# Self-attention: v in a row of its own, the outputs turned in the row of q, VectorE's small work spread over four rows

## The edit

v of batch n + 1 is made in row 3 of batch n, behind the second turn, where it was made in row 0 of its own batch behind the scores. The outputs of batch n - 2 are turned back in row 1 ahead of the scores, where they were turned in row 3 behind them; they now wait for the copy of xt in place of the copy of k, and q waits for their scaling (`o_done`). On VectorE the copy of v comes first in row 0, the scaling of the outputs (`shares`) first in row 1 and the norm's statistics first in row 3, a batch earlier; GpSimd's sum moves from row 0 of the next batch to row 2.

```diff
@@ gpsimd
-                if c == 0 and inside(n - 3, C):
-                    m = n - 3
+                if c == 2 and inside(n - 2, C):
+                    m = n - 2
@@ vector
             def slot(g, r, n, c, inside):
+                if c == 0 and inside(n, C):
+                    keep_v(g, n)
                 if c == 1 and inside(n - 1, C):
                     invert(g, n - 1)
-                if c == 1 and inside(n - 3, C):
-                    norm.dve_stats(dve, g, n - 3)
+                if c == 1 and inside(n - 2, C):
+                    shares(g, n - 2)
+                if c == 3 and inside(n - 2, C):
+                    norm.dve_stats(dve, g, n - 2)
                 if c == 2 and inside(n - 3, C):
                     norm.dve_apply(dve, g, n - 3, lambda k: batch_of(g, n - 3)[:, :, k].rearrange("p a d -> p (a d)"))
                 for h in range(HEADS):
-                    if h == 2 and c == 0 and inside(n, C):
-                        keep_v(g, n)
-                    if h == 2 and c == 3 and inside(n - 2, C):
-                        shares(g, n - 2)
@@ tensor
             def q(g, n):
                 wait(pe, xt_done, g, n)
+                wait(pe, o_done, g, n - 4)
@@ tensor, turn_output
-            def turn_output(g, n, after_k, after_v):
+            def turn_output(g, n, after_x, after_v):
                 wait(pe, o_copied, g, n)
                 wait(pe, o_done, g, n - 1)
-                if after_k:
-                    wait(pe, k_done, g, n + 4)
+                if after_x:
+                    wait(pe, xt_done, g, n + 4)
@@ tensor, slot
+                if c == 1 and inside(n - 2, C):
+                    turn_output(g, n - 2, inside(n + 2, C), inside(n, C))
                 if inside(r + 2):
                     scores(g, r + 2)
-                if c == 0 and inside(n, C):
-                    v(g, n, inside(n + 1, C))
-                if c == 3 and inside(n - 2, C):
-                    turn_output(g, n - 2, inside(n + 2, C), inside(n, C))
                 if inside(r):
                     turn(g, r, 2)
                 if c < 3 and inside(n + 2, C):
                     (turn_x, q, k)[c](g, n + 2)
+                if c == 3 and inside(n + 1, C):
+                    v(g, n + 1, inside(n + 2, C))
```

## The computation

```python
B, N, D, H = 16, 512, 128, 4                   # HEAD_DIM = 32
qkv = (h @ W).reshape(B, N, 3, H, 32).transpose(2, 0, 3, 1, 4)
q, k, v = qkv
mask = jnp.where(adj == 0, -jnp.inf, 0.0)
scores = jnp.einsum('bhid,bhjd->bhij', q, k) / np.sqrt(32) + mask
attn = jax.nn.softmax(scores, axis=-1)
out = jnp.einsum('bhij,bhjd->bhid', attn, v)
out = out.transpose(0, 2, 1, 3).reshape(B, N, D)
x = layernorm(x + out)
```

## Baseline

| what | value |
| --- | --- |
| median of three runs | 1437.31 us |
| profiled execution, its own time | 1436.15 us |
| span of the profiled execution | 1434.3 us |
| TensorE (PE) busy, whole span | 1219.1 us, 85% |
| VectorE (DVE) busy | 897.9 us, 63% |
| ScalarE (ACT) busy | 661.7 us, 46% |
| GpSimd (POOL) busy | 317.9 us, 22% |
| 1100 to 1200 us: PE, DVE, ACT busy | 94.83, 72.66, 89.32 us of 100; granted PE clock 1.00 |

### One profiled run, no edit

How to read it: one execution, slowest core, us unless ns; L and a number is a source line. 1 busy time by engine, 2 the same in 40 slices (tenths; PEclk the granted TensorE clock), 3 DMA queues, 4 the chain that set the end, 5 groups by cost and what they waited for, 6 DMA issues and landing times. The chain is left out here.

```text
span 1434.3 us, 22488 instructions
## 1 busy us (share of the span) xinstructions
PE 1219.1 (85%) x6912; PEld 950.0 (66%) x6912; DVE 897.9 (63%) x2412; ACT 661.7 (46%) x1446; POOL 317.9 (22%) x366
## 2 busy tenths in 40 slices
PE   5799999999597998898899883695858999999995
PEld 3579888888485896797697683584725555555542
DVE  6813434343446677777867777636956678777775
ACT  2212020202024564554553652243228898898894
POOL 0044242511403112311411113222520011111112
PEclk9899999999878999999999887798769999999998
DMA  6010000000200000000000001100000000000001
GB/s 189 0 30 23 8 22 7 22 7 0 86 1 1 1 1 0 0 0 0 0 0 0 1 1 37 47 0 1 0 0 1 2 16 15 7 15 15 8 16 30
DMA packets 25512, 21.94 MB, mean 15 GB/s; under 512 B 2406, under 2 KB 20332, under 8 KB 25324
## 3 DMA queue, kind: packets, MB, share of 16 engines
q1 hardware_dynamic: 25452, 21.20, 5.0%
HBM read 17.00 MB, written 4.19 MB: 15 GB/s over the span
## 5 line engine op out<-in xcount | busy, mean ns | idle before, releaser
L1719 DVE CUSTOM_DVE_ANT_0 t_prob<-t_banks,t_mask 128x512 f32<-128x512 f32 x256 | 167.9, 685 | 78.2 <-PE t_banks L1784 76.9
L1680 ACT ACTIVATE t_prob<-t_prob,t_low 128x512 f32<-128x512 f32 x256 | 185.2, 725 | 0.0
L919 ACT ACTIVATE d_gates<-d_banks,d_gate_bias 128x264 f32<-128x264 f32 (+2 forms) x312 | 161.6, 572 | 49.6 <-PE d_banks L100 39.4
L1792 PEld LDWEIGHTS t_banks<-ident,t_prob 128*128 128x128 f32 x1024 | 112.9, 141 | 107.9 <-issue 42.7
L1792 PE MATMUL t_banks<-ident,t_prob 128*128 128x128 f32 x1024 | 149.4, 279 | 11.9 <-DVE t_prob_turned L1728 10.7
L1688 ACT COPY t_prob_turned<-t_banks 128x512 f32<-128x512 f32 x192 | 111.5, 581 | 33.5 <-PE t_banks L1792 32.6
L149 DVE TENSOR_SCALAR x_all<-ln_sum,ln_mean_var,ln_rstd 128x128 f32 (+1 forms) x256 | 70.9, 340 | 36.0 <-POOL ln_rstd L141 35.7
L506 ACT CAST base_split<-ps_base 128x512 fp32r<-128x512 f32 x32 | 18.8, 588 | 157.5 <-PE ps_base L100 157.5
L98 PE MATMUL d_banks<-d_h_dozens,d_wih_split 128*128 128x264 f32 (+1 forms) x208 | 66.0, 317 | 15.9 <-DVE d_h_dozens L996 9.9
L925 ACT ACTIVATE d_gates<-d_state 128x512 f32<-128x512 f32 (+2 forms) x88 | 45.7, 519 | 72.7 <-DVE d_state L1024 43.0
L1784 PE MATMUL t_banks<-t_qk 32*128 32x512 f32 x512 | 73.9, 647 | 2.8 <-DVE t_low L1719 2.8
(11 more groups left out here) (344 smaller groups left out, 3282.9 us busy)
## 6 DMA issues: line engine op xcount, KB each, us to landing
x_all<-in_x SPq DMA_DIRECT2D x16, 256.0 KB, 5.6
xt<-in_xT SPq DMA_DIRECT2D x16, 256.0 KB, 2.6
out<-x_all SPq DMA_DIRECT2D x16, 256.0 KB, 2.3
s_adjt<-in_adjT SPq DMA_DIRECT2D x1, 1024.0 KB, 5.7
s_adj<-in_adj SPq DMA_DIRECT2D x1, 1024.0 KB, 8.0
d_at<-in_adjT SPq DMA_DIRECT2D x1, 1024.0 KB, 5.3
d_wih<-in_WihT SPq DMA_DIRECT2D x1, 1024.0 KB, 4.9
e_adj<-in_adj SPq DMA_DIRECT2D x1, 1024.0 KB, 5.6
```

Of the source, the lines that this page charges most:

```text
L919: act.activation(gates[:, k % 2, GATE[gate], 0:columns(k)], ps[:, n % RING, 0:columns(k)], ACT.Tanh, bias=gate_b[:, p - 1, GATE[gate]:GATE ...
L1680: act.activation(prob[:, r % RING, h], prob[:, r % RING, h], ACT.Exp, bias=low[:, r % RING, h:h + 1], scale=-1.0, accum_out=sums[:, r // C ...
L1719: dve.tensor_tensor_reduce(prob[:, r % RING, h], ps[:, S + h], mask[:, r % C], 1.0, -BIG, ALU.add, ALU.min, low[:, r % RING, h:h + 1]).the ...
L1792: last = pe.transpose(ps[:, T + h % 2, k * P:(k + 1) * P], prob[:, r % RING, h, k * P:(k + 1) * P], ident[:])
```

## Timing with the edit

The kernel now needs 1.2% less time.

The change makes the kernel faster: 1416.64 us (four runs, 1415.42 to 1422.22) against 1436.76 us (1431.28 to 1438.73). The ratio is 0.9875, with a 95% interval of 0.985 to 0.99.

The account below looks back on a forecast made before the run. The prediction took the matrix engine as the limit in self-attention. Saving 0.7 us a batch over 15 batches, 11 us, plus 5 us in the tail gave -16 us: 1421 us, range 1411 to 1431.

Parts of the forecast that it names:

- TensorE as the limit: Self-attention, 1240 to 1327 us, four batches: the matrix engine is idle for little more than two named waits.
- The cause of the second old wait: Third transposes of row 3 wait 1.9 us over four batches, because scaling the outputs delays VectorE's copy of the last head.
- The new wait for the copy of xt: Turned outputs, ahead of row 1's scores, wait for VectorE's last work in row 0; about 0.6 us is given back.
- The gain of a batch: Per self-attention batch of about 21.7 us: 1.3 us of waits go, 0.6 returns, 0.7 remains; 11 us over 15 batches.
- The tail: After the last scores: with scaling ahead of the norm, the last sum waits only for the last outputs, 5 us earlier.
- The sum of -16 us: Whole kernel: 11 us over 15 batches plus 5 us at the end, giving 1421 us.
- The other side: Rows 0 and 1 become one serial chain, late masks hold row 2's scores: 0.8 us more a batch, 1444 us; slower, chance 0.07.

## Review

### Why the prediction was right

The main cause of the gain: each batch lost 1.3 us of TensorE's time to two waits behind VectorE, 0.85 us of it in front of the turned x, because v was still in the one PSUM bank that all the small work shares, and 0.47 us for the copy of the last head, which came late behind the scaling of the outputs. The change removes both and puts one wait of 0.56 us, for the same bank, in their place, so that a batch takes 20.90 us in place of 21.75. Neither part does it alone: with v alone in row 3 the kernel took 1434.41 us, with the outputs alone in row 1 it took 1434.35 us, against 1435.91 us for the kernel before beside them; their ratios to it are 1.0003 and 0.9988, where both together gave 0.9875. Either half leaves two users of the bank close together in one row, and the wait is in that row (1.27 us in row 3 with v moved alone, 0.82 us in row 0 with the outputs moved alone).

Point by point:

- TensorE as the limit. Right: over eleven whole batches it was busy 224.57 of 239.27 us before and 223.52 of 229.92 after, and with the copy of xt put one mask earlier 222.88 of 223.17. In every kernel the change of the batch was the change of TensorE's waits to within about 0.2 us.
- The cause of the second old wait, forecast as the scaling delaying the copy of the last head. In part right: the rows of the kernel before below show the scaling and the copy in that order. But the wait stands in front of the second transposes of the row 0 that follows, not of the third ones of row 3 as the forecast had it, and the scaling is not the whole cause. With the outputs and their scaling moved alone 0.31 us of it stayed; with v moved alone it went, although the scaling stayed among the masks. So v in row 3, which brings TensorE there later, does at least a good part of what the forecast gave to the scaling's new place; the two were not parted further.

```profile
1266.24 0.69 DVE L1748 TENSOR_TENSOR t_o_all<-t_banks,t_recip 128x512 f32<-128x512 f32 x1
...
1267.45 0.68 DVE L1728 COPY t_prob_turned<-t_banks 128x512 f32<-128x512 f32 x1
...
1268.19 0.66 PE L1792 MATMUL t_banks<-ident,t_prob 128*128 128x128 f32 x4 [0.47 <-DVE t_prob_turned L1728]
```

- The new wait for the copy of xt, forecast at 0.6 us a batch. Right: the trace shows 2.4 us over four batches, and with that copy put ahead of the last mask the batch fell by 0.61 us, to 20.29 us, and the kernel took 1412.5 us.
- The gain of a batch, forecast at 0.7 us; measured 0.85. The old waits less the new one make 1.33 - 0.56 = 0.77 us. The trace has the last 0.1 us in TensorE's busy time, which fell by 1.05 us over eleven batches (224.57 to 223.52) for the same matmuls; why is not shown.
- The filling of the pipeline was missing from the sum. In the first two batches there are no outputs to turn yet, so the old wait goes and no new one comes, and v's own time moves into a row 3 that is as long with it as without it (4.06 and 4.70 us in both kernels): row 0 of these two batches fell by 1.3 and 1.8 us, and the first eleven rows by 3.4 us.
- The tail was mis-sized: 5 us forecast, 2.9 measured. The forecast had the last sum wait only for the last outputs, once their scaling goes ahead of the norm before it. Counted from the last scores, that sum came 3.6 us earlier (22.8 to 19.2 us), and what stands behind it took 0.7 us longer (8.2 to 8.9). The reason given was only half of the cause: with the scaling kept early and only the statistics and GpSimd's sum put back to their old places, the tail was 31.8 us, no better than the 31.0 before. The scaling's place alone does nothing for the tail; the norm has to come earlier too.
- The sum of -16 us came out: 16.7 us by the traces from the first scores to the end, and the ratio's interval says 14 to 22 us. That it came out so closely is in part luck: two misses, the tail (2 us too much) and the filling (3.4 us left out), partly cancel.
- The other side, a chain through rows 0 and 1 that makes late masks hold up the scores behind them, did not come in the changed kernel. A mild form of it is real: with the statistics behind the scaling in row 1 the masks of that row started 0.7 us later and it took 0.39 us longer; TensorE waited 0.18 us there for the copy of the last head. The kernel with v's copy back among the masks, 1439.48 us and 1.4 us a batch slower than the changed one, is no case of it: there TensorE waited 1.76 us for the bank that this copy empties.

Where the missing 2.1 us of the tail went is read from the trace and was not tried by itself. The last norm, in the kernel before and then in the changed one:

```profile
1425.11 0.68 DVE L1748 TENSOR_TENSOR t_o_all<-t_banks,t_recip 128x512 f32<-128x512 f32 x1
1426.07 1.26 POOL L1669 TENSOR_TENSOR ln_sum<-x_all,t_o_all 128x512 f32<-128x512 f32 x1 [2.02 <-DVE t_o_all L1748]
1427.37 0.87 DVE L124 BATCH_NORM_STATS2 ln_stats<-ln_sum 128x6 f32<-128x128 f32 x4 [1.57 <-POOL ln_sum L1669]
```

```profile
1409.84 0.66 DVE L1748 TENSOR_TENSOR t_o_all<-t_banks,t_recip 128x512 f32<-128x512 f32 x1
...
1410.48 1.02 POOL L141 TENSOR_TENSOR ln_rstd<-ln_var_eps,ln_power 128x4 f32<-128x4 f32 x1 [0.18 <-POOL ln_var_eps L138]
1411.47 1.26 POOL L1669 TENSOR_TENSOR ln_sum<-x_all,t_o_all 128x512 f32<-128x512 f32 x1
1411.53 2.05 DVE L149 TENSOR_SCALAR x_all<-ln_sum,ln_mean_var,ln_rstd 128x128 f32<-128x128 f32 x4 [1.03 <-POOL ln_rstd L141]
1413.50 0.86 DVE L124 BATCH_NORM_STATS2 ln_stats<-ln_sum 128x6 f32<-128x128 f32 x4
```

The last sum did not wait for the last outputs alone. It started 0.97 us after their scaling had ended, where it was 0.28 before; until then GpSimd was still at the root of the norm before it (L141). The statistics then started 0.77 us after the sum's end, where it was 0.04 before; until then VectorE was still at the norm of the batch before (L149), which took 2.05 us beside the sum in place of 1.12. That is 0.69 + 0.73 = 1.4 us; the last 0.7 us stays open.

The Trainium skill, in "Perfetto Trace Analysis", section "Identifying Performance Opportunities", says that one gap repeating on the engine that should be full can mean that SBUF or PSUM is short. The trace agrees that far: the gap of 0.85 us came back in every batch and all eight banks were in use. But no space was needed here: another order of the users of one bank took that gap away, leaving one of 0.56 us for the same bank, and one copy moved by a place took that too.

### What to carry to other kernels

Where one buffer is handed round several small jobs, put between each two of them enough other work to cover the copy that frees the buffer, and try the moves together: moving one at a time showed nothing here. Move the emptying copy with its producer, into the time in which its engine waits anyway; the new order on the matrix engine without it left this kernel a little slower than before (1439.48 us against 1436.34). Then look at the wait that the new order makes, since it may be a matter of one place in another engine's order: here 0.61 us a batch more.

### What the runs showed of the hardware

VectorE's norm of a tile (L149), started beside a GpSimd sum, ended only with that sum. The tile view of the norm's sum in the kernel before, from 1412 us to the end (duration ns min/median/max), and then of the changed kernel, from 1405.9 to 1408.3 us:

```profile
L149 DVE TENSOR_SCALAR x_all<-ln_sum,ln_mean_var,ln_rstd x12: 339/341/346, 1417.4 to 1431.2; 128x128 f32<-128x128 f32 x12
L1669 POOL TENSOR_TENSOR ln_sum<-x_all,t_o_all x3: 1262/1267/1277, 1413.1 to 1426.1; 128x512 f32<-128x512 f32 x3
```

```profile
L149 DVE TENSOR_SCALAR x_all<-ln_sum,ln_mean_var,ln_rstd x4: 335/342/1307, 1406.2 to 1407.9; 128x128 f32<-128x128 f32 x4
L1669 POOL TENSOR_TENSOR ln_sum<-x_all,t_o_all x1: 1375/1375/1375, 1406.5 to 1406.5; 128x512 f32<-128x512 f32 x1
```

The timeline of the changed kernel's tail, the first and the third norm on VectorE, and GpSimd's sum beside the first (the second pair stands above in the rows of the last norm, at 1411.47 and 1411.53 us):

```profile
1406.17 2.07 DVE L149 TENSOR_SCALAR x_all<-ln_sum,ln_mean_var,ln_rstd 128x128 f32<-128x128 f32 x4
1406.53 1.38 POOL L1669 TENSOR_TENSOR ln_sum<-x_all,t_o_all 128x512 f32<-128x512 f32 x1 [4.30 <-DVE t_o_all L1748]
...
1416.51 1.12 DVE L149 TENSOR_SCALAR x_all<-ln_sum,ln_mean_var,ln_rstd 128x128 f32<-128x128 f32 x4 [1.61 <-POOL ln_rstd L141]
```

The third norm, with no sum beside it, takes 1.12 us. Before, the two never overlapped in the tail, and no norm of a tile took over 346 ns. After, one of four took 1307 ns, about the length of the sum that started at 1406.5 us. The traces of the four kernels made from the changed one have two such cases each in the tail, 1281 to 1307 ns. It does not hold for every VectorE instruction: in the changed kernel the 14 masks that lie wholly beside a sum take 691 to 692 ns, and the 228 that meet none 679 to 693. The Trainium skill, in "SBUF — State Buffer", section "Who interferes with whom", says that VectorE in its two-port modes and GpSimd share a pair of ports that one holds for a whole instruction while the other blocks; the rows fit that, but no run took this overlap away and left the rest, and no trace shows in which mode the norm ran, so the cause is not shown.

The other thing is how much the layers that nobody touched vary: the first scores of the self-attention start between 1060.6 and 1070.9 us in the seven traces, 10.3 us apart, about half of the whole gain. Between two kernels that share those layers, the distances inside the changed stretch (20.29, 20.90, 21.30 us a batch) told more than the times.
